# Interleaving the last front steps of a BitNet layer with the first convolution units, two bank pairs, a shorter scale chain

### What does this kernel compute?

```python
def act_quant(x):
    scale = 127.0 / jnp.clip(jnp.max(jnp.abs(x), axis=-1, keepdims=True), 1e-05)
    return jnp.clip(jnp.round(x * scale), -128, 127) / scale
def bit_linear(x, w):          # weight_quant: ternary weights times their mean
    xq = x + jax.lax.stop_gradient(act_quant(x) - x)
    wq = w + jax.lax.stop_gradient(weight_quant(w) - w)
    return jnp.einsum('bsd,hd->bsh', xq, wq)
y = L1_cond_ref(x, cond, ...)                  # rank-30 projection of each token
h = bit_linear(y, w1)                          # 256 -> 1024
h = silu(depthwise_conv1d(h, conv_w, conv_b))  # 3 taps along the sequence
x = x + bit_linear(h, w2)                      # 1024 -> 256
```

### Which lines change?

On TensorE, ScalarE and VectorE front steps 6 to 9 are put between units 0 to 8. Units now use two bank pairs (banks 0 to 3) alternately, so that banks 4 to 7 stay with the fronts. One convolution buffer and one side-tap buffer change places in SBUF, away from the buffers of the fronts. The scale chain goes from clamp, reciprocal, multiply (and reciprocal again for the step) to clamp with multiply, reciprocal.

```diff
-        conv = [..., wdec[:, 26 * D:26 * D + S], wdec[:, 8 * D:8 * D + S]]
+        conv = [..., wdec[:, 26 * D:26 * D + S], wdec[:, 4 * D:4 * D + S]]
-        side = [[wdec[:, o * D:o * D + S] for o in pair] for pair in ((0, 4), (12, 16))]
+        side = [[wdec[:, o * D:o * D + S] for o in pair] for pair in ((0, 8), (12, 16))]
         def unit_banks(n):
-            pair = n % 4 if n < HC else n % 2
+            pair = n % 2
# ScalarE
+            def hidden_unit(n):
+                silu(n)
+                magnitudes(n)
             for k in range(STEPS // B + 2):
                 front(k)
-            front(STEPS - 2)
-            front(STEPS - 1)
-            front(STEPS)
             middle_tap(0)
-            front(STEPS + 1)
+            front(6)
             middle_tap(1)
-            for n in range(2, HC + 1):
-                silu(n - 2)
-                middle_tap(n)
-                magnitudes(n - 2)
+            hidden_unit(0)
+            middle_tap(2)
+            front(7)
+            hidden_unit(1)
+            middle_tap(3)
+            hidden_unit(2)
+            middle_tap(4)
+            front(8)
+            hidden_unit(3)
+            middle_tap(5)
+            hidden_unit(4)
+            middle_tap(6)
+            front(9)
+            hidden_unit(5)
+            middle_tap(7)
+            hidden_unit(6)
+            middle_tap(8)
# VectorE, scales(s); token_scales(b) in the same way
-                link(dve.tensor_scalar(amax_g[:, two], amax[:, two], MIN_ABS, None, ALU.max))
-                link(dve.reciprocal(inv_a[:, two], amax_g[:, two]))
-                dve.tensor_scalar(qscale[:, two], inv_a[:, two], MAXQ, None, ALU.mult).then_inc(token_scales_done, 1)
+                link(dve.tensor_scalar(qstep[:, two], amax[:, two], MIN_ABS, 1.0 / MAXQ, ALU.max, ALU.mult))
+                dve.reciprocal(qscale[:, two], qstep[:, two]).then_inc(token_scales_done, 1)
# VectorE, order (steps(s), a second reciprocal, is gone)
-            for k in range(STEPS - 2, STEPS + 1):
-                front(k)
+            scales(5)
             convolve(0)
+            quantise(5)
             convolve(1)
+            scales(6)
             convolve(2)
-            for n in range(3, HC + 1):
-                convolve(n)
-                raise_peak(n - 2)
+            quantise(6)
+            raise_peak(1)
+            convolve(3)
+            scales(7)
+            raise_peak(2)
+            convolve(4)
+            quantise(7)
+            raise_peak(3)
+            convolve(5)
+            raise_peak(4)
+            convolve(6)
+            raise_peak(5)
+            convolve(7)
+            raise_peak(6)
+            convolve(8)
# TensorE
             def unit(n):
-                if n >= 4:
-                    wait_banks(pe, unit_before(n))
-                elif n >= 2:
-                    pe.wait_ge(parts_evacuated, STEPS)
+                if n >= 2:
+                    wait_banks(pe, n - 2)
-            front(STEPS - 2)
             unit(0)
-            front(STEPS - 1)
+            front(6)
             unit(1)
-            front(STEPS)
-            front(STEPS + 1)
-            for n in range(2, HC + 1):
-                unit(n)
+            unit(2)
+            front(7)
+            unit(3)
+            unit(4)
+            front(8)
+            unit(5)
+            unit(6)
+            front(9)
+            unit(7)
+            unit(8)
```

More of the change, by code:

```diff
@@ L245, in moe_bitnet_program @@
         n = B * HC * S // 4
-        conv = [early[:, n:n + S], early[:, n + S:n + 2 * S], wdec[:, 26 * D:26 * D + S], wdec[:, 8 * D:8 * D + S]]
+        conv = [early[:, n:n + S], early[:, n + S:n + 2 * S], wdec[:, 26 * D:26 * D + S], wdec[:, 4 * D:4 * D + S]]
         CONV = len(conv)
-        side = [[wdec[:, o * D:o * D + S] for o in pair] for pair in ((0, 4), (12, 16))]
+        side = [[wdec[:, o * D:o * D + S] for o in pair] for pair in ((0, 8), (12, 16))]
         qT = [h_cut[:, :, :].rearrange("p a b -> p (a b)").rearrange("p (f t) -> p f t", f=HC),
@@ L262, in moe_bitnet_program @@
         amax = sb("amax", [P, NT], F32)
-        amax_g = sb("amax_g", [P, NT], F32)
-        inv_a = sb("inv_a", [P, NT], F32)
         qscale = sb("qscale", [P, NT], F32)
@@ L276, in moe_bitnet_program @@
         amax2 = sb("amax2", [P, NT], F32)
-        amax2_g = sb("amax2_g", [P, NT], F32)
-        inv2 = sb("inv2", [P, NT], F32)
         qscale2 = sb("qscale2", [P, NT], F32)
@@ L421, in unit_banks @@
         def unit_banks(n):
-            pair = n % 4 if n < HC else n % 2
+            pair = n % 2
             return ps[:, pair * 2:pair * 2 + 2, :].rearrange("p a b -> p (a b)")
-        def unit_before(n):
-            return max(m for m in range(n) if (m % 4 if m < HC else m % 2) == (n % 4 if n < HC else n % 2))
         def on_pool(n):
@@ L1296, in front @@
                     scales(k - 1)
-                    steps(k - 1)
                     quantise(k - 1)
@@ L1326, in token_scales @@
                 link(ins)
[L1327 to L1331, removed]
+                link(dve.tensor_scalar(qstep2[:, t], amax2[:, t], MIN_ABS, 1.0 / MAXQ, ALU.max, ALU.mult))
+                dve.reciprocal(qscale2[:, t], qstep2[:, t]).then_inc(hidden_scales_done, 1)
                 link(dve.tensor_scalar(ostep[:, t], qstep2[:, t], w_step[:, 1:2], None, ALU.mult))
```

### What did one profiled run look like?

How to read it: one execution, slowest core, us unless ns; L and a number is a source line. 1 busy time by engine, 2 the same in 40 slices (tenths; PEclk the granted TensorE clock), 3 DMA queues, 4 the chain that set the end, 5 groups by cost and what they waited for, 6 DMA issues and landing times.

```text
span 397.9 us, 10643 instructions
## 1 busy us (share of the span) xinstructions
PE 314.1 (79%) x3149; PEld 244.4 (61%) x3150; DVE 282.0 (71%) x647; ACT 232.2 (58%) x495; POOL 128.6 (32%) x170
## 2 busy tenths in 40 slices
PE   4899644999999999899999999618986933764573
PEld 4466134889889889798888999514543311432452
DVE  2599973577765787568765566354767998789887
ACT  3544501498564675376655456445876997895272
POOL 7140012355555555455454464320000001441100
PEclk9995655999999999999999999958999995989689
DMA  6985396444532543322322323151000000012206
GB/s 201 387 312 218 107 269 232 132 103 107 144 63 49 152 134 61 68 40 41 54 40 41 54 40 54 15 160 65 0 2 0 0 0 2 26 54 66 68 0 213
DMA packets 29224, 37.52 MB, mean 94 GB/s; under 512 B 8022, under 2 KB 24598, under 8 KB 28950
## 3 DMA queue, kind: packets, MB, share of 16 engines
q1 hardware_dynamic: 21782, 26.55, 19.5%
q0 software_dynamic: 7424, 10.75, 14.0%
HBM read 24.25 MB, written 10.95 MB: 88 GB/s over the span
## 4 chain that ended last, share of the span: by engine, by line
PE 54%; DVE 24%; issue 10%; ACT 6%; DMA 3%; SPq 2%; DVEq 0%; ACTq 0%; POOL 0%; POOLq 0%
PE ps L1539 21%; PE ps L1557 20%; DVE peak L1317 4%; DVE early L1336 3%; PE ps L1591 2%; DVE early L1307 2%; DVE w_area L1057 2%; PE ps L1624 2%; PE ps L1514 2%; DVE wdec L1307 2%; DVE x_sb L1344 1%; PE ps L1406 1%; SPq L462 1%; DVE h_tok L1074 1%; DMA early<-h_rows,row_now 1%
## 5 line engine op out<-in xcount | busy, mean ns | idle before, releaser
L818 ACT ACTIVATE early<-ps,b_now 128x128 f32<-128x128 f32 x256 | 80.0, 364 | 68.9 <-PE ps L1539 64.8
L1539 PE MATMUL ps<-early,w_area 128*128 128x128 f16 x1536 | 92.9, 221 | 5.8 <-issue 4.2
L1539 PEld LDWEIGHTS ps<-early,w_area 128*128 128x128 f16 x1536 | 88.7, 99 | 10.3 <-issue 7.6
L1557 PE MATMUL ps<-w_area,early 128*128 128x256 f16 x768 | 89.9, 273 | 1.1 <-issue 0.5
L1557 PEld LDWEIGHTS ps<-w_area,early 128*128 128x128 f16 x768 | 71.4, 98 | 13.2 <-DVE early L1220 2.0
L659 POOL DMA_INDIRECT x_rows<-early,row_of_result x32 | 51.8, 1620 | 57.5 <-issue 32.2
L1220 DVE TENSOR_TENSOR early<-early 128x256 f16<-128x256 f32 x128 | 54.7, 427 | 4.4
L1218 DVE CAST early<-early 128x256 f16<-128x256 f32 x128 | 38.8, 303 | 23.6 <-ACT early L818 23.5
L1624 PE MATMUL ps<-h_tok,w1qT 128*128 128x512 f16 x128 | 32.6, 407 | 19.9 <-DVE early L1309 13.7
L1229 DVE SCALAR_TENSOR_TENSOR early<-ps,weight_now,peak 128x256 f32<-128x256 f32 x32 | 15.5, 484 | 36.8 <-PE ps L1557 36.8
L642 POOL DMA_INDIRECT early<-h_rows,row_now x32 | 32.5, 1014 | 25.1 <-POOL row_now L639 25.1
(11 more groups left out here) (235 smaller groups left out, 465.6 us busy)
## 6 DMA issues: line engine op xcount, KB each, us to landing
w_area<-in_L_ffn_W_dram SPq DMA_DIRECT2D x8, 1024.0 KB, 5.3
wdec<-in_L_cond_W_dec_dram SPq DMA_DIRECT2D x1, 3855.0 KB, 16.9
x_sb<-in_x_dram SPq DMA_DIRECT2D x4, 512.0 KB, 4.9
x_rows<-x_sb SPq DMA_DIRECT2D x1, 2048.0 KB, 7.2
h_rows<-h_cut SPq DMA_DIRECT2D x4, 512.0 KB, 4.0
wdec<-in_L_ffn_w_dram SPq DMA_DIRECT2D x2, 1024.0 KB, 7.1
x_sb<-x_rows SPq DMA_DIRECT2D x8, 256.0 KB, 5.3
h_cut<-early POOLq DMA_DIRECT2D x8, 256.0 KB, 2.3
```

The costliest lines, as they stand in the source:

```text
L818: ins = act.activation(g32[v][:, f * P:(f + 1) * P], hidden(f), ACT.Gelu, bias=b1_now[:, u, f:f + 1], scale=1.0 / W_SCALE)
L1539: ins = pe.matmul(dst, w[u][:, c * F + f * P:c * F + (f + 1) * P], xgT[v][:, (part_x * DC + c) * P:(part_x * DC + c + 1) * P], start=(m == ...
L1557: ins = pe.matmul(ps[:, 4 + v, 0:D], g[v][:, f * P:(f + 1) * P], w[u][:, WN + f * D:WN + (f + 1) * D], start=(f == 0 and m == 0), stop=(f ...
```

### What were the times without the change?

| what | value |
|---|---|
| median of three runs | 401.08 us |
| profiled execution, its own time | 399.61 us |
| its span | 397.9 us |
| PE, PEld, DVE busy | 314.1, 244.4, 282.0 us |
| ACT, POOL busy | 232.2, 128.6 us |
| DVE busy, 285 to 300 us | 10.80 of 15.00 |
| DVE busy, 310 to 320 and 320 to 330 us | 9.71 and 9.89 of 10.00 |
| granted TensorE clock, 330 to 340 us | 0.55 |

### What was predicted before the run?

ScalarE's loop was taken to bound the fronts at 4.03 us a step, VectorE the rest from about 305 us at 3.64 us a unit. Terms +2.2 and -0.4 gave +1.8; forecast 402.6 us, range 398.3 to 405.8.

### Did it help?

Run time went up by 1.4%.

The median went from 401.10 us to 407.96 us in the first set of five runs each (403.82 to 408.73 after, 400.06 to 402.14 before): 1.0141 times the time before, 95% interval 1.0108 to 1.0175. A second set, ten runs of the same kernel, had a median of 404.27 us against 401.92 us: 1.0065, interval 1.0036 to 1.0094. This second ratio leaves out one run of 409.48 us and four of the kernel before at 405.2 to 408.5 us as slow ones, while nothing is left out of the first. The intervals do not meet, so the size of the loss depends on the set; the two traces of the kernel after, of executions of 403.82 and 403.61 us, are of the lower size.

What follows compares the result with a forecast made beforehand.

Steps and rivals of the forecast that it cites:

- later convolution 8: Interleaved fronts and units: VectorE idle time ends convolution 8 near 336.6 us, not 334.35, starting hidden scales about 2.2 us later.
- two hidden scale chains: Scales of the hidden values, VectorE thought alone: the shorter chain saves 0.2 us in each, -0.4 us in all.
- +1.8: Whole kernel: +2.2 us for convolution 8 and -0.4 us for the hidden scale chains, half of it called doubtful.
- The front loop: Front steps: ScalarE's loop from project_up to project_up sets 4.03 us; one 0.17 us operation less saves next to nothing.
- 0.3 us that it counted for the fronts: All front steps together: the shorter scale chain saves 0.3 us, already included in the +2.2 us.
- The idle pieces of VectorE: Interleaved stretch from 292.9 us: VectorE waits 292.9 to 296.1, then 1.8 us at front 6, 2.0 us after scales(6).
- The clock half of the prediction's faster case: Unit 10: spread matmuls keep TensorE's clock up, 1.73 us for 3.57; with shorter idle pieces, near 398.8 us; faster 0.18.
- The bank pairs, held to cost nothing: Units 0 to 8: two bank pairs cost nothing more at full clock; unit and tap fit between two convolutions.

### Why was the prediction wrong?

**The outcome and its main cause.** The forecast was 402.6 us (398.3 to 405.8), slower the likelier side. The first set measured 407.96 us against 401.10, outside the range; a second set of ten runs measured 404.27 against 401.92. The traces place 2.44 us of loss behind the start of scales(5), the scale chain of front 5. The main cause is order on in-order engines: ScalarE stood at a tap or at a front copy while the round trip of the projection (ScalarE rounds and copies, TensorE projects, VectorE reduces) waited behind it, so VectorE idled 8.25 us between the scales of front 5 and convolution 8, against 4.48 us before. With only ScalarE's and VectorE's order in those steps altered, and the same TensorE program, that idle time fell to 4.73 us, the stretch from scales(5) to the first peak reduction from 48.28 to 44.95 us, and the kernel took 401.25 us, 0.9966 times the kernel before (0.9936 to 0.9996). The second cause, about 1.3 us, is the wait of VectorE for GpSimd below.

**The steps that failed, as terms.** The prediction added +2.2 us for a later convolution 8 and -0.4 us for the two hidden scale chains, "where VectorE is alone". In the traces convolution 8 came 3.4 us later; TensorE at full clock behind it gave 2.1 back; the first hidden scale chain gave 0.7; VectorE was not alone there, and its wait for GpSimd cost 1.3 in the stretch behind; the stretch of the second chain grew by 0.5. Together that is +2.4 us where +1.8 was forecast, so the nearness of the two sums is partly luck. What put the first set outside the range is another 4.4 us on top, which no trace holds. The sum of +1.8 on 401.08 us also gives 402.9 us, not the 402.6 that was forecast.

**The front loop: right.** The prediction held that a front step is closed by ScalarE's loop and that one VectorE operation less shortens it by next to nothing. The step stayed at 4.03 us, and with the shorter chain alone the kernel took 402.67 us against 401.92 (ratio 1.0024, 0.9991 to 1.0058); the work that VectorE no longer did there came back as idle time, 5.69 us for 4.48 up to convolution 8. The 0.3 us that it counted for the fronts did not appear either.

**The idle pieces of VectorE: mechanism right, size too small.** It followed the new orders and found pieces of idle time of 3.2, 1.8 and 2.0 us; the trace has 3.71, 1.75 and 2.79. The first was counted short mainly because unit 0 was given 1.73 us from the end of the copy of the turned tokens (evac_xq): it started 0.15 us behind it and took 1.89 us, and the tap 1.21 us. In the third, TensorE had idled 3.62 us and came back slow: project_up took 1.34 us for 1.13 and the transposes 0.98 for 0.57, at a granted clock of 0.83 between 310 and 320 us. Convolution 8 ended 45.8 us after the start of scales(5) where the prediction had 44.7, and 42.4 before. Two terms that the prediction left out nearly cancel: a running maximum of 1.2 us moved ahead of convolution 8, and six operations of 0.2 us went from the chains of three fronts.

**How that reached the hidden scales: too high.** The +2.2 us was carried whole to the first hidden scales. The stretch up to the peak reduction grew by 1.28 us only, as the reduction started 2.5 us behind the end of convolution 8 in place of 4.6. Unit 10 ran at 2.4 GHz, 1.89 us for 3.57, and the peak transposes ahead of the reduction took 0.4 us less: that is all of the 2.1 us. The clock half of the prediction's faster case came true, and was still not enough to make the kernel faster. The two bank pairs brought it: unit 10 took 1.89 us without the interleaving as well.

**The hidden scale chains, -0.4 us: failed.** The first chain did take 0.69 us less (4.75 to 4.06 us to the scale row's copy), as its clamp waited about 0.2 us for GpSimd in place of 0.67, and one operation less gave the 0.2 us that the prediction counted. But the small product at its end moved into GpSimd's next addition and took 1.92 us in place of 0.23. GpSimd's addition is tied to the tap of unit 9, which starts 2.1 to 2.2 us after the end of convolution 7 in both kernels, while the peak reduction came nearer to convolution 8 (7.21 us behind its start before, 5.09 after), since unit 10 and the transposes were faster. The same 1.92 us stand in the trace with two bank pairs and no interleaving, and not in the one with the shorter chain alone. The late product delayed convolution 10, that the two conversions which open GpSimd's way to its second unit, and that every step up to the last raise_peak: 29.99 us in place of 28.66. With the product alone moved behind convolution 10 the stretch from the scale row to the last raise_peak took 28.49 us and the kernel 402.27 us against 402.33 (0.9974, 0.9934 to 1.0015). The Trainium skill, "SBUF — State Buffer", section "Who interferes with whom", says that GpSimd and VectorE share a pair of SBUF ports as an exclusive lock held for a whole instruction, that a tensor_scalar can need it, and that an operation with at most one SBUF input does not, unless it runs in a mode that uses both pairs of ports. The traces agree: `ostep` ended within 0.03 us of GpSimd's addition, and the first half of a convolution, which reads PSUM, took 1.23 us beside it. The second chain gained nothing: the stretch from the last raise_peak to its scale row grew from 6.77 to 7.29 us, because the products that TensorE does between the turned peaks and the scale row, and the scale row itself, ran longer (1.91 us for 1.56, and 2.32 for 2.07), at a granted clock of 0.50 from 379 to 381 us; the shorter chain lies beside them.

**The bank pairs, held to cost nothing: right for waits in the interleaved order, wrong beyond them.** With all of the change but the interleaving the kernel took 403.93 us (1.0047, 1.0018 to 1.0075): there unit 2 has no free pair, and VectorE waits 2.0 us for its tap. In the interleaved order that wait does not appear. But the pairs also spread TensorE's work, which made unit 10 1.7 us faster and so brought the small product under GpSimd's addition.

**What stays open.** Four of the first five runs took 407 to 409 us and one of the next ten 409.48; the kernel before also had four runs of 405 to 408.5 us among 31, but none above 402.14 us among the five beside the first set. No trace shows such a run, and the mean clock does not sort them (0.904 at 407.02 us, 0.883 at 408.73). The range was too narrow for that spread. The stages explain 2.4 us of loss, near the second set's 2.35, not the 6.9 us of the first. How much would be gained if both causes were mended at once was not run. The exchange of two SBUF buffers was never run alone; the convolutions and running maxima ahead of the hidden scales take as long in both traces.

### What carries over to other kernels?

When work of two stages is interleaved on engines that run in order, place the links of the longest cross-engine round trip ahead of the long private work: rounding ahead of the tap, reduction ahead of the convolution. Here the same instructions in two orders differed by 3.3 us in the stretch. Follow the new times to the next engine pair as well: a phase shift of 2 us put a VectorE operation of 8 elements a partition under a 2 us GpSimd addition. A shorter dependent chain is worth something only where no other loop of equal length runs beside it, which the idle time of the engine that it feeds shows (here it grew from 0.94 to 1.34 us a step).

### What did the runs show of the hardware?

A VectorE tensor_scalar of 128x8 elements took 1.92 us instead of 0.23 us in all five traces in which it fell under a GpSimd tensor_tensor of two SBUF operands, and its end is that of the GpSimd operation. A raise_peak, tensor_tensor with both inputs in SBUF, took 2.71 us in place of 1.22 us in the trace in which it started 0.36 us behind the start of a later addition of GpSimd, and 2.08 us in another in which it started 1.00 us behind.

TensorE's clock moved by as much as the change itself: one and the same unit of eight matmuls took 1.89 us or 3.57 us. In the kernel before it had idled 9.05 us ahead of the unit that took 3.57 us; in the kernel after it had idled 1.75 us ahead of the unit in the same place, which took 1.89 us. The granted clock from 330 to 340 us was 0.55 in the kernel before.
